# Smaller routed rows, all of them kept on chip, and padding sent between the unit loads

## What was changed

- A row is now x, attention output, shift (minus mean times rstd), rstd and token number, 259 words. xn is no longer in it: ScalarE makes it again from x, rstd and shift when a unit has been loaded, one step before TensorE transposes it (`normalise_unit`).
- In the attention stage xn goes into a ring of its own (4 sequences); VectorE multiplies and adds instead of subtracting and multiplying. All rows stay in SBUF, so that loads of x wait for no sent row.
- The powers are computed for groups of 1, 1, 2 and then 4 sequences (before 1, 1 and then 2). GpSimd runs four instructions per group instead of two. Statistics run 6 steps ahead instead of 4.
- The padding blocks go out one ahead of each of the unit loads 8 to 15, and not all eight ahead of unit load 10.
- The weight sum runs in 8 pieces (before 4), the weight split in 8 pieces (before 4), one per step; the tables of the early units are made in two steps, those of the rest in three.
- The first TensorE instruction waits for Wq and Wk alone and not for all five small loads. The loads of x for sequences 16 to 31 stand behind those of W1 and W2.

```diff
-    ROW = 3 * D + 1
-    PITCH = ROW + 1
+
+    ATT, SHIFT, RSTD, ID, POS = D, 2 * D, 2 * D + 1, 2 * D + 2, 2 * D + 3
+    ROW = ID + 1
+    PITCH = POS + 1
-    RB = 16
+    RX = 4
+    RS = 16
...
-    ln_groups = [(0, 1), (1, 2)] + [(b, b + 2) for b in range(2, B, 2)]
+    ln_groups = [(0, 1), (1, 2), (2, 4)] + [(b, b + 4) for b in range(4, B, 4)]
...
         def _(sp):
             def load_x(b):
-
-                if b >= RB:
-                    sp.wait_ge(row_sent[b % RB], 32 * (b // RB))
-                i = b % RB * TB
-                sp.dma_start(rows[:, i:i + TB, 0:D],
-                             x_tiles[:, b * TB:(b + 1) * TB, :]).then_inc(x_in[b % RB], 16)
-
-            for b in range(RB):
+                sp.dma_start(rows[:, b * TB:(b + 1) * TB, 0:D],
+                             x_tiles[:, b * TB:(b + 1) * TB, :]).then_inc(x_in[b], 16)
+
+            for b in range(B // 2):
                 load_x(b)
             sp.dma_start(w1_all[:, :].rearrange("p (e h) -> p e h", e=E), w1_dram).then_inc(w1_loaded, 16)
             for c in range(HC):
                 sp.dma_start(w2_sb[c][:, :].rearrange("p (e d) -> p e d", d=D),
                              w2_dram[:, :, c, :]).then_inc(w2_loaded, 16)
+            for b in range(B // 2, B):
+                load_x(b)
             sp.wait_ge(pad_ready, 1)
             sp.dma_start(buf[VOID_ROW:VOID_ROW + UNIT, :].rearrange("(h p) r -> p h r", p=P),
                          pad_rows[:, :, :]).then_inc(void_sent, 16)
-            for b in range(RB, B):
-                load_x(b)
 
...
-            def send_pads():
-
-                sp.wait_ge(counts_read, 2)
-                for e in range(E):
-                    row = sp.value_load(pad_row_i[0:1, e:e + 1], min_val=0, max_val=VOID_ROW - UNIT)
-                    sp.dma_start(buf[bass.ds(row, UNIT), :].rearrange("(h p) r -> p h r", p=P),
-                                 pad_rows[:, :, :]).then_inc(pads_sent, 16)
+            def send_pad(e):
+
+                row = sp.value_load(pad_row_i[0:1, e:e + 1], min_val=0, max_val=VOID_ROW - UNIT)
+                sp.dma_start(buf[bass.ds(row, UNIT), :].rearrange("(h p) r -> p h r", p=P),
+                             pad_rows[:, :, :]).then_inc(pads_sent, 16)
 
 
             sp.wait_ge(early_rows, 1)
-            for b in range(RG * EARLY_R - RB, RG * EARLY_R):
-                sp.wait_ge(row_sent[b % RB], 32 * (b // RB + 1))
+            for b in range(RG * EARLY_R - RS, RG * EARLY_R):
+                sp.wait_ge(row_sent[b % RS], 32 * (b // RS + 1))
             for k in range(EARLY):
-                if k == RC + 2:
-                    send_pads()
+                if k == RC:
+                    sp.wait_ge(counts_read, 2)
+                if 0 <= k - RC < E:
+                    send_pad(k - RC)
                 load_unit(k)
             sp.wait_ge(rest_rows, 1)
-            for b in range(B - RB, B):
-                sp.wait_ge(row_sent[b % RB], 32 * (b // RB + 1))
+            for b in range(B - RS, B):
+                sp.wait_ge(row_sent[b % RS], 32 * (b // RS + 1))
             sp.wait_ge(pads_sent, 16 * E)
             sp.wait_ge(void_sent, 16)
...
                 pool.wait_ge(moments_ready, g + 1)
                 pool.tensor_scalar(var_eps[:, n], moments[:, n, 1], EPS, None, ALU.add).then_inc(eps_added, 1)
+                pool.tensor_scalar(neg_mean[:, n], moments[:, n, 0], -1.0, None, ALU.mult)
                 pool.wait_ge(eps_added, g + 1)
-                pool.tensor_tensor(rstd[:, n], var_eps[:, n], neg_half[:, 0:(hi - lo) * TB],
-                                   ALU.pow).then_inc(rstd_ready, 1)
+                pool.tensor_tensor(rows[:, n, RSTD], var_eps[:, n], neg_half[:, 0:(hi - lo) * TB],
+                                   ALU.pow).then_inc(rstd_powered, 1)
+                pool.wait_ge(rstd_powered, g + 1)
+                pool.tensor_tensor(rows[:, n, SHIFT], neg_mean[:, n], rows[:, n, RSTD],
+                                   ALU.mult).then_inc(rstd_ready, 1)
 
...
-                if s + 3 < B and s % 2 == 1:
+                if s + 3 < B and s >= 1 and s % 4 == 1:
...
-            def sum_w1(q):
+            def sum_w1(e):
 
                 act.wait_ge(w1_loaded, 16)
-                act.activation(w1_lo[q][:, :].rearrange("p (e m) -> p e m", e=E), w1_of(q), ACT.Abs,
-                               accum_out=w_sum[:, q:q + 1]).then_inc(w_summed, 1)
-
-            def split_w1(q):
+                act.activation(w1_lo[e // 2][:, e % 2 * H:(e % 2 + 1) * H], w1_all[:, e * H:(e + 1) * H], ACT.Abs,
+                               accum_out=w_sum[:, e:e + 1]).then_inc(w_summed, 1)
+
+            def split_w1(i):
                 act.wait_ge(scale_ready, 1)
-                act.activation(w1_hi[q][:, :].rearrange("p (e m) -> p e m", e=E), w1_of(q), ACT.Copy,
-                               scale=w_scale[:, 0:1]).then_inc(hi_ready, 1)
+                act.activation(w1_part(w1_hi, i), w1_of(i), ACT.Copy, scale=w_scale[:, 0:1]).then_inc(hi_ready, 1)
 
...
+            def normalise_unit(k):
+                s, slot = k % 2, k % RC
+                act.wait_ge(in_loaded[slot], 16 * (k // RC + 1))
+                if k >= 2:
+                    act.wait_ge(xsT_done, k - 1)
+                for h in range(2):
+                    last = act.activation(xs[:, s, h, :], tile_in[:, slot, h, 0:D], ACT.Identity,
+                                          bias=tile_in[:, slot, h, SHIFT:SHIFT + 1],
+                                          scale=tile_in[:, slot, h, RSTD:RSTD + 1])
+                last.then_inc(xs_ready, 1)
 
-                if 8 <= s < 8 + HC:
-                    sum_w1(s - 8)
-                if 16 <= s < 16 + HC:
-                    split_w1(s - 16)
+                if 6 <= s < 6 + E:
+                    sum_w1(s - 6)
+                if 17 <= s < 17 + W_PIECES:
+                    split_w1(s - 17)
+                if 0 <= s - C0 + 1 < UNITS:
+                    normalise_unit(s - C0 + 1)
...
             def normalise(b):
-                g = ln_group_of[b]
-                dve.wait_ge(rstd_ready, g + 1)
-                dve.wait_ge(moments_ready, g + 1)
+                dve.wait_ge(rstd_ready, ln_group_of[b] + 1)
+                if b >= RX:
+                    dve.wait_ge(xnT_done, b - RX + 1)
                 for h in range(TB):
-                    i, n = b % RB * TB + h, b * TB + h
-                    last = dve.tensor_scalar(rows[:, i, D:2 * D], rows[:, i, 0:D], moments[:, n, 0:1],
-                                             rstd[:, n:n + 1], ALU.subtract, ALU.mult)
+                    i = b * TB + h
+                    last = dve.tensor_scalar(xn[:, b % RX, h, :], rows[:, i, 0:D], rows[:, i, RSTD:RSTD + 1],
+                                             rows[:, i, SHIFT:SHIFT + 1], ALU.mult, ALU.add)
                 last.then_inc(xn_ready, 1)
 
...
+            def early_units_placed():
+                n, q = slice(0, EARLY), slice(0, E)
...
+            def rest_units_placed():
+                a, q = slice(0, E), slice(E, 2 * E)
...
+            def rest_units_listed():
+                n = slice(EARLY, UNITS)
...
-            normalise(0)
             stats_of(3)
             moments_of(2)
             moments_of(3)
+            normalise(0)
+            stats_of(4)
+            stats_of(5)
+            moments_of(4)
+            moments_of(5)
...
-                if s + 4 < B:
-                    stats_of(s + 4)
+                if s + 6 < B:
+                    stats_of(s + 6)
...
-                if s + 4 < B:
-                    moments_of(s + 4)
+                if s + 6 < B:
+                    moments_of(s + 6)
                 if s == RG * EARLY_R + RG + 2:
                     early_units()
-                if s == 13:
+                if s == RG * EARLY_R + RG + 3:
+                    early_units_placed()
+                if s == 15:
                     scale_of_w1()
-                if 18 <= s < 18 + 3 * HC and (s - 18) % 3 == 0:
-                    split_w1((s - 18) // 3)
+                if 18 <= s < 18 + W_PIECES:
+                    split_w1(s - 18)
...
                 if s == B + 3:
                     rest_units()
+                if s == B + 4:
+                    rest_units_placed()
+                if s == B + 5:
+                    rest_units_listed()
...
-            pe.wait_ge(w_loaded, 80)
+            pe.wait_ge(wqk_loaded, 32)
...
             def sum_w1():
-                pe.wait_ge(w_summed, HC)
-                pe.wait_ge(places_ready, 1 + (12 - RG - 2) // RG)
-                for q in range(HC):
-                    last = pe.matmul(bank[R_BANK][:, 0:P], w_sum[:, q:q + 1].broadcast_to([P, P]), ident[:, :],
-                                     start=(q == 0), stop=(q == HC - 1))
+                pe.wait_ge(w_summed, E)
+                pe.wait_ge(places_ready, 1 + (14 - RG - 2) // RG)
+                for e in range(E):
```

(106 more changed lines are left out.)

## The program it belongs to

```python
x = L0_attn_X
xn = _layernorm(x, axis=-1)                       # (x - mean) / sqrt(var + 1e-5)
# attention: Q = xn @ Wq, K = xn @ Wk, V = xn @ Wv; causal softmax(Q K^T / 8) @ V
s = _L0_attn_ref(xn, L0_attn_Wq, L0_attn_Wk, L0_attn_Wv)
# expert of a token: argmax(xn @ Wg + bg); y = gelu(xn @ W1[e]) @ W2[e]
g = _silu(_L0_ffn_ref(xn, L0_ffn_W1, L0_ffn_W2, L0_ffn_Wg, L0_ffn_bg))
x = x + s * g
```

## The kernel as it stood

| | before |
|---|---|
| time, median of 3 runs (lowest to highest) | 278.15 us (274.26 to 279.61) |
| profiled execution, its own time | 276.63 us |
| profiled execution, span | 274.9 us |
| mean granted TensorE clock | 0.956 of full speed |
| TensorE (PE) busy | 232.6 us (85%) |
| VectorE (DVE) busy | 171.1 us (62%) |
| GpSimd (POOL) busy | 167.1 us (61%) |
| ScalarE (ACT) busy | 141.7 us (52%) |
| chain that ended last: PE, DVE, issue, DMA, sync queue | 55%, 18%, 7%, 6%, 5% |
| unit loads (tile_in<-expert_rows) | 39 of 385.0 KB, median 3.6 us to landing |
| padding blocks (expert_rows<-pad_rows) | 9 of 385.0 KB, median 5.0 us to landing |

### Profiler output for the unedited kernel

The page is one execution under the profiler, slowest core; times in us unless marked ns, Lnnn a source line. Parts: engine busy times, 40 slices in busy tenths (PEclk is TensorE's granted clock), DMA queues, the critical chain, the costliest instruction groups (busy, mean ns, idle before and its releaser), DMA issues.

```text
span 274.9 us, 6980 instructions
## 1 busy us (share of the span) xinstructions
PE 232.6 (85%) x1928; PEld 216.5 (79%) x1928; DVE 171.1 (62%) x700; ACT 141.7 (52%) x326; POOL 167.1 (61%) x210
## 2 busy tenths in 40 slices
PE   0899999899799996589994299999999999999800
PEld 0788989787798885479994299999999999999800
DVE  4589888998999885667552135555555555555410
ACT  2485894899465836354442044445544555555300
POOL 5712788788888877773775025566655566655550
PEclk9999999999999999899999579999999999999975
DMA  6997345444443343993479924555465455550000
GB/s 170 262 335 231 109 155 162 170 157 155 155 153 137 115 147 145 326 369 125 143 260 294 271 98 119 157 177 153 128 186 154 151 159 155 149 151 23 0 0 0
DMA packets 34307, 44.72 MB, mean 163 GB/s; under 512 B 4427, under 2 KB 29135, under 8 KB 34272
## 3 DMA queue, kind: packets, MB, share of 16 engines
q1 hardware_dynamic: 26960, 27.32, 33.9%
q0 software_dynamic: 6592, 16.83, 17.2%
q10 hardware_dynamic: 720, 0.14, 0.2%
HBM read 23.90 MB, written 21.28 MB: 164 GB/s over the span
## 4 chain that ended last, share of the span: by engine, by line
PE 55%; DVE 18%; issue 7%; DMA 6%; SPq 5%; POOL 3%; ACT 2%; POOLq 1%; ACTq 0%; DVEq 0%
PE bank L919 21%; PE bank L902 5%; PE bank L901 5%; PE bank L903 5%; DMA tile_in<-expert_rows 3%; PE bank L871 3%; PE bank L779 2%; DVE rows L499 2%; PE bank L789 2%; SPq L272 2%; PE bank L822 2%; PE bank L799 2%; DVE stats L483 2%; PE bank L808 2%; DVE masked L513 1%
## 5 line engine op out<-in xcount | busy, mean ns | idle before, releaser
L361 POOL DMA_INDIRECT out_dram<-tile_out,tile_in x78 | 76.4, 979 | 62.5 <-DVE tile_out L707 48.8
L919 PE MATMUL bank<-w_sb,hidden 128*128 x624 | 77.3, 278 | 0.0
L352 POOL DMA_INDIRECT expert_rows<-rows x64 | 65.4, 1022 | 18.7 <-issue 17.3
L919 PEld LDWEIGHTS bank<-w_sb,hidden 128*128 128x128 f32 x624 | 74.1, 195 | 0.7 <-issue 0.2
L447 ACT ACTIVATE hidden<-bank,h_scale 128x512 f32<-128x512 f32 x78 | 50.2, 688 | 32.8 <-PE bank L903 32.7
L677 DVE TENSOR_SCALAR xs_hi<-bank 128x256 f16<-128x256 f32 x39 | 16.5, 424 | 63.0 <-PE bank L871 63.0
L901 PE MATMUL bank<-xs_hi,w_hi 128*128 128x256 f16 x156 | 43.7, 280 | 1.3 <-DVE pad_row_i L619 1.3
L902 PE MATMUL bank<-xs_lo,w_hi 128*128 128x256 f16 x156 | 43.7, 280 | 0.0
L903 PE MATMUL bank<-xs_hi,w_lo 128*128 128x256 f16 x156 | 43.6, 279 | 0.0
L456 ACT ACTIVATE tanh_y<-bank 128x256 f32<-128x256 f32 x39 | 15.0, 384 | 44.6 <-PE bank L919 44.6
L394 ACT ACTIVATE probs<-masked,neg_max 128x128 f32<-128x128 f32 x32 | 13.0, 405 | 32.0 <-DVE neg_max L513 31.9
(11 more groups left out here) (129 smaller groups left out, 439.6 us busy)
## 6 DMA issues: line engine op xcount, KB each, us to landing
tile_in<-expert_rows SPq DMA_DIRECT2D x39, 385.0 KB, 3.6
rows<-in_L_attn_X_dram SPq DMA_DIRECT2D x32, 128.0 KB, 3.0
expert_rows<-pad_rows SPq DMA_DIRECT2D x9, 385.0 KB, 5.0
w_all<-in_L_ffn_W_dram SPq DMA_DIRECT2D x1, 2048.0 KB, 10.6
w_sb<-in_L_ffn_W_dram SPq DMA_DIRECT2D x4, 512.0 KB, 9.7
out_dram<-tile_out,tile_in POOLq DMA_INDIRECT x78, 2.5
expert_rows<-rows POOLq DMA_INDIRECT x64, 3.4
wvg<-in_L_attn_Wv_dram ACTq DMA_DIRECT2D x1, 64.0 KB, 2.7
```

What stands on the lines that cost most here:

```text
L352: pool.indirect_dma_start(out=buf[:, :], in_=r[:, 0:ROW], in_offset=None, out_offset=bass.IndirectOffsetOnAxis(ap=r[:, ROW:PITCH].bitcast( ...
L361: pool.indirect_dma_start(out=out_rows, in_=tile_out[:, slot, h, :], in_offset=None, out_offset=bass.IndirectOffsetOnAxis(ap=tile_in[:, sl ...
L919: last = pe.matmul(bank[DOWN_BANK[s]][:, h * D:(h + 1) * D], hidden[:, s, c, h * P:(h + 1) * P], w2_sb[c][:, bass.ds(firsts[k], D)], start ...
```

## Measured

The edit saved 3.0% of the run time.

The changed kernel takes 267.9 us (median of 4 runs, 267.23 to 268.48), the kernel before 276.93 us (4 runs, 274.26 to 279.61): ratio 0.9704 with a 95% interval of 0.9612 to 0.9797. The profiled execution took 267.23 us, its span 265.5 us, 9.4 us less than before.

The account below looks back on a forecast made before the run. It took TensorE to bound the unit stage, one unit every 3.3 us, and VectorE to be near a limit in the attention stage; 278.15 - 10 + 2.9 - 2.5 = 268.5 us, between 262 and 274 us.

Parts of the forecast that it names:

- the hole: Unit stage, 143 to 158 us, TensorE busy 6.60 of 15 us: spreading padding blocks and shorter rows win 10 us.
- the rest of the change: Outside the hole: costs of 2.9 us against 2.5 us won back from smoother VectorE work.
- The wait that was to remain: TensorE's 8.40 us wait for unit 10's load shrinks to 1 or 2 us, still held by GpSimd's late output sends.
- The clock: After the wait TensorE runs slowly, 16 down projections taking 3.08 instead of 1.79 us; 3 us to be won.
- A later start: GpSimd: a four-column power takes 1.04 us, each group has four steps instead of two; costs about 1.5 us.
- four more matmuls: Extra matmuls for the weight sum, costing 0.4 us.
- Smoother VectorE work: Attention stage: smaller pieces of weight splitting and tables on VectorE, near a limit, take back 2.5 us of TensorE idling.
- Powers that come late: Attention stage: GpSimd delivers each batch of four powers late; 2.5 us at seven groups, 17.5 us, would bring 286 us.
- ScalarE at the transition: Start of units: ScalarE waits for the first unit's load one step before TensorE did; perhaps 1 us.

## Looking back

### Why the prediction was right

The prediction was 268.5 us; 267.9 us was measured. Its main step held: the hole closed, because the padding blocks no longer stood ahead of a load. That the number is so close is partly luck. It started from 278.15 us for the kernel before, which takes 276.93 us over four runs; the hole gave 1.4 us more than forecast; and the rest of the change, forecast to cost 0.4 us net, cost 2.0.

- **The hole in the unit stage, forecast at -10 us, -11.4 us in the profiles, and the main cause of the gain.** The kernel before sent eight padding blocks on the sync queue ahead of the load of unit 10, so TensorE stood 8.40 us and then ran at a granted clock of 0.50. With only the padding blocks spread between the unit loads, and rows still 385 words long, the kernel takes 265.28 us against 274.03 us on the same chip, and 265.48 against 275.40 us on another. With everything else of the change but the padding in one block, it takes 276.62 us. What made the load late is the issuing: it could go out only at 150.89 us, behind eight issues of 1.5 us each, and goes out at 142.10 us when the blocks are spread and nothing else is changed; from issue to landing it took 5.17 us in the one and 4.82 us in the other. The Trainium skill (DMA: Bandwidth & Descriptors, section "Queues, rings and completion order") says that the sync engine owns one row of rings and that each DMA engine takes up the descriptors of a ring in order. The traces don't contradict it, but the two times to landing show that this order cost little here; the sync engine's own order of issue cost the 8.8 us.
- **The wait that was to remain, 1 to 2 us.** It was forecast because the load of unit 10 still has to wait for GpSimd's output sends. That load did go out late, at 144.78 us, and landed at 147.8 us, but TensorE began the unit at 149.6 us on its normal beat of 3.3 us. This term was zero, and it is why the hole gave more than forecast. It was close: with the powers computed for groups of two sequences, and unit 0 4.8 us later for it, the same load went out at 151.26 us, and unit 10 came 0.3 us behind the beat.
- **The clock, forecast at 3 us, measured at 2.85 us.** The step from unit 10 to 11 was 6.2 us and is 3.3 us. The granted clock in the kernel before was 0.50 of full speed, that is 1.2 GHz, between 151.7 and 161.9 us, after TensorE had run out of work; in the changed kernel it is 1.00 there. TensorE: Matmul & The Clock Gate, in the Trainium skill, section "HAM oscillation — how this bites in real kernels", describes just this, a wait for a DMA after which the next work starts cold; the 3.08 us of 16 down projections, against 1.79 us, agree.
- **A later start, forecast at +1.5 us, and four more matmuls, at +0.4 us: neither shows.** The first transpose came 0.6 us earlier (7.36 against 7.94 us), and by sequence 22 both kernels stand at 71.7 us. The sequence of GpSimd instructions was indeed longer, but the first TensorE instruction no longer waits for five small loads and starts at 3.69 instead of 6.10 us. The term's price was too low for the later groups: a power for four sequences has eight columns and takes 1.7 us, and 1.04 us is that for four columns.
- **Smoother VectorE work, forecast at -2.5 us: this step failed.** It took VectorE's 25.36 of 28 busy us for the limit of the attention stage. Nothing came of it: TensorE is busy for 24.62 us of these 28 after the change, for 25.65 before, the last sequence starts 1.0 us later and unit 0 1.4 us later. What ends last there is GpSimd. The first unit load waits until GpSimd has scattered the rows of sequence 23, and in eight traces unit 0 starts 7.8 to 8.1 us after that send. From 37 us to that send GpSimd is never idle for more than 0.6 us in the changed kernel; it sends one block of rows every 1.28 us with the powers in between, so each further instruction pushes all later sends back. With the powers computed for groups of two sequences again, the send and unit 0 moved back by 4.8 us and the time rose to 273.48 us; with the shift made by one VectorE instruction, and two GpSimd instructions fewer for each group, both came 1.9 us earlier and the time fell from 266.82 to 265.22 us. The prediction named GpSimd as near its limit, but only as a risk to the normalisation, and not as what sets the start of the units.
- **Why unit 0 is later than in the kernel before.** It isn't GpSimd's four instructions for a group: in the changed kernel it takes 68.9 us from the fifth block of rows to the last of sequence 23, in the kernel before 69.5 us, as the larger groups save there what the added instructions cost. But it starts that stretch later, at 37.4 instead of 35.3 us, since it first stands 3.35 us for VectorE's statistics of four sequences, 0.50 us before; with powers for groups of two that wait is gone. The 1.4 us are no larger than the scatter between traces of the same attention code, so their size is open.
- **Powers that come late, the strongest way to the other side in the prediction (17.5 us): it stayed small.** VectorE waited 2.7 us for them over the whole kernel, 0.7 us before.
- **ScalarE at the transition, forecast at +1 us, measured at +0.8 us** between unit 0 and unit 2 (6.5 against 5.7 us). The waits of the changed kernel from 101 to 122 us show the new link (us in total, times, longest):

```profile
ACT xs L472 <- DMA tile_in<-expert_rows: 5.7, 2, 5.2
...
PE bank L917 <- ACT xs L472: 4.7, 1, 4.7
```

  TensorE waited 2.8 us for the load itself before; now it waits 4.7 us for ScalarE. How much of the 0.8 us is the order of ScalarE's work and how much the lower clock that followed was not separated.

Sum of what was measured: -11.4 + 1.4 + 0.8 - 0.2 (between unit 2 and unit 9) = -9.4 us, and the span is shorter by 9.4 us; between the medians it is 9.0 us. In the end the shorter rows, xn made again in the units and the larger power groups, taken together, bought nothing: the padding order alone, on the kernel before, takes 265.48 us where the full change takes 266.82 us on the same chip.

### What to carry to other kernels

Look at what stands ahead of the next needed load on the same queue: eight transfers that nobody awaits cost some 9 to 11 us when issued in one go and nothing when spread one to a load, with the DMA engines as busy as before. Count the instructions of the engine that issues the scatters: there a small arithmetic instruction is not cheap, since it delays all sends behind it, and with them whatever waits for the last of them. Larger groups save such instructions, but the engine may then stand until the whole group is there, here 3.35 us. When two changes come together, run the smaller one alone; here it carried the whole gain and a little more.

### What the runs showed of the hardware that was not expected

- With the DMA engines 0.98 busy at 303 GB/s over 15 us (the padding order alone, on the kernel before), unit loads of 385 KB still came in time, that of unit 10 by 0.4 us; in that kernel the median load took 4.0 us to land, against 3.6 us in the kernel before.
- Eight padding blocks in a row took 8.92 us on the sync queue at 259 words a row and 10.68 us at 385 words: a third fewer bytes, a sixth less time. Counted to the issue of the load behind them it is 9.7 and 11.8 us, 1.2 and 1.5 us a block. The length of such a block is only partly a matter of bytes.
- GpSimd's scatter of a row block took 0.97 us, whether the rows had 385 or 259 words:

```profile
L371 POOL DMA_INDIRECT expert_rows<-rows x64 | 65.4, 1022 | 22.9 <-issue 20.8
```

  This is the row of the changed kernel's page; the kernel before has the same 65.4 us and 1022 ns. Shorter rows give nothing back to the engine that was the limit.
- A power for eight columns took 1.66 to 1.77 us on GpSimd, for four 1.04 us and for two 0.72 us: 0.16 us a column over a fixed 0.4 us. Grouping pays only for that fixed part and the instructions around it.
